# Selective scan regrouped: four states by 32 channels on the partitions, input products on GpSimd, output products on VectorE

## The edit

A tile of the scan now holds 4 states of 32 channels instead of one state of 128 channels; there are 64 tiles as there were 64 scans. Delta and delta times x are written to DRAM once (4 transfers) and read back 16 times, each time with 32 channels repeated on the four partition groups. One matmul now gives the B rows of 4 states, and one the C rows, good for 4 tiles each. The decay rates are rearranged once by 16 small matmuls. Per tile GpSimd makes the product with B (from SBUF), ScalarE the Exp, now into PSUM, VectorE the scan and then the product with C, read from PSUM; TensorE sums all 64 products, with a matmul that folds the four states to 32 rows. The Fourier units have 2 PSUM banks instead of 4, ScalarE copies both their parts out, and the sums that combine them are on GpSimd instead of VectorE. The softplus is done in pairs.

```diff
+        self.a_rep = sb("decay_rates", [128, 64])
+        self.rows = nc.dram_tensor("scan_rows", (4, 128, 2 * L), F32)
...
 def l1_inputs
+    def sync(sp, S):
+        for i in range(4):
+            yield 40 + i
+            sp.wait_ge(S["du"], i + 1)
+            sp.dma_start(m.rows[i, :, :].rearrange("p (a n) -> p a n", a=2), m.work[:, C_ROWS + 2 * i:C_ROWS + 2 * i + 2, :]).then_inc(m.moved[f"out{i}"], 16)
...
 def l1_core
+    DA_PS, C_PS, B_PS, SUM_PS, UNIT_PS = (0, 1), (2, 3), 4, 5, (6, 7)
+    def sync(sp, S):
+        for q in range(4 * len(PHASES)):
...
+            rows = m.rows[i, 32 * b:32 * b + 32, :].unsqueeze(0).to_broadcast([4, 32, 2 * L])
+            sp.dma_start(m.work[:, pair[0]:pair[1] + 1, :].rearrange("p a n -> p (a n)"), rows).then_inc(m.moved[f"in{buf}"], 16)
...
     def tensor(pe, S):
+        def add(first):
+            for i in range(first, first + 2):
+                pe.wait_ge(S["hc"], i + 1)
+                q = slice(32 * (i % 4), 32 * (i % 4) + 32)
+                nc.tensor.matmul(m.ps[SUM_PS][q, :], m.T("ident_st"), hc(i), start=(i % 32 < 4), stop=(i % 32 >= 28)).then_inc(S["summed"], 1)
...
     def scalar(a, S):
+                if i >= 2:
+                    a.wait_ge(S["h"], i - 1)
+                nc.scalar.activation(da_of(i)[:, :], m.s(pair_of(i)[0]), ACT.Exp, scale=m.a_rep[:, c:c + 1]).then_inc(S["da"], 1)
...
     def vector(v, S):
+        def product(i):
...
+            nc.vector.tensor_tensor(hc(i), h_of(i), m.ps[C_PS[i // GROUP % 2]][:, :], ALU.mult).then_inc(S["hc"], 1)
+        for i in range(TILE_COUNT):
...
+            nc.vector.tensor_tensor_scan(h_of(i)[:, s], da_of(i)[:, s], dbu_of(i)[:, s], 0.0, ALU.mult, ALU.add).then_inc(S["h"], 1)
+            if i:
+                product(i - 1)
-            nc.vector.tensor_tensor(two(C_DBU), two(C_DU + 2 * e), m.ps[B_PS[i % 2]][:, :].unsqueeze(1).to_broadcast([128, 2, L]), ALU.mult).then_inc(S["dbu"], 1)
-                nc.vector.tensor_tensor_scan(m.s(C_HS[i % 2] + k)[:, s], m.s(C_DA + 2 * (i % 2) + k)[:, s], m.s(C_DBU + k)[:, s], 0.0, ALU.mult, ALU.add).then_inc(S["h"], 1)
...
     def gpsimd(g, S):
-            nc.gpsimd.tensor_tensor(hc(i), two(C_HS[i % 2]), m.s(C_CS + i % 2).unsqueeze(1).to_broadcast([128, 2, L]), ALU.mult).then_inc(S["hc"], 1)
+                nc.gpsimd.tensor_tensor(dbu_of(i), m.s(pair_of(i)[1]), m.s(C_BREP + i // GROUP % 2), ALU.mult).then_inc(S["dbu"], 1)
+            for unit in evens(i - LEAVE, ("conv", "time")):
+                combine(unit)
+            for unit in evens(i - FINISH, ("conv",)):
+                finish(unit)
```

More of the change, by code:

```diff
@@ L113 @@
 W_FIRST = WAT["inp"][0]
+REPS = ((6, 7), (73, 74), (10, 11), (12, 13), (14, 15), (16, 17))
+MOVES = tuple(f"out{i}" for i in range(4)) + tuple(f"in{i}" for i in range(len(REPS)))
 class Sems(dict):
@@ L163, in __init__ @@
         self.stores = Sems(nc, ctx, "stored")
-        for names, group in ((LOADS, self.loads), (range(2), self.stores)):
+        self.moved = Sems(nc, ctx, "moved")
+        for names, group in ((LOADS, self.loads), (range(2), self.stores), (MOVES, self.moved)):
             for name in names:
@@ L347, in vector @@
         link(nc.vector.tensor_tensor(pc, pc, sm[:, 1:5], ALU.add))
-        link(nc.vector.tensor_scalar(sm[:, 23:87], sm[:, 23:87], -1.0, None, ALU.mult))
+        nc.vector.tensor_scalar(sm[:, 23:87], sm[:, 23:87], -1.0, None, ALU.mult).then_inc(S["decay"], 1)
     def scalar(a, S):
@@ L368, in tensor @@
         last.then_inc(S["projected"], 1)
+        yield AT + 59
+        pe.wait_ge(S["decay"], 1)
+        pe.wait_ge(m.loads["tables"], 16)
+        rates = sm[:, 23:87].rearrange("p (a g r) -> p a g r", a=4, r=4)
+        for b in range(4):
+            for r in range(4):
+                last = nc.tensor.matmul(m.ps[5][32 * r:32 * r + 32, 16 * b:16 * b + 16], m.T("ident")[:, 32 * b:32 * b + 32], rates[:, :, :, r], start=True, stop=True)
+        last.then_inc(S["decay_rows"], 1)
     def gpsimd(g, S):
@@ L911 @@
 C_TH = (2, 32)
+delta_of = lambda m, i: m.s(C_ROWS + 2 * i)
+du_of = lambda m, i: m.s(C_ROWS + 2 * i + 1)
 def l1_inputs(nc, m):
@@ L1005, in scalar @@
         nc.scalar.preload_act_table_set(LN_EXP)
[L1006 to L1011, removed]
+        for pair in ((0, 1), (2, 3)):
+            for i in pair:
+                a.wait_ge(S["sp_in"], i + 1)
+                nc.scalar.activation(m.s(C_T + i), m.s(C_T + i), ACT.Exp).then_inc(S["sp_exp"], 1)
+            for i in pair:
+                a.wait_ge(S["sp_exp"], i + 1)
+                nc.scalar.activation(m.s(C_T + i), m.s(C_T + i), ACT.Ln, bias=m.small[:, 122:123]).then_inc(S["sp_ln"], 1)
         for k in range(2):
@@ L1089, in l1_core, with tile_of @@
     sq = xc
-    two = lambda slot: m.work[:, slot:slot + 2, :]
-    hc = lambda i: two(C_HC[i % 2])
-    STEPS = [(e, n) for e in range(2) for n in range(NS)]
     HALF = L // 2 + 1
-    B_PS, C_PS, SUM_PS = (0, 1), 2, 3
-    POOL_STEPS = [i for i in range(len(STEPS) - 4) if i % 3 == 1]
-    vector_adds = lambda end: sum(i not in POOL_STEPS for i in range(end))
+    DA_PS, C_PS, B_PS, SUM_PS, UNIT_PS = (0, 1), (2, 3), 4, 5, (6, 7)
+    TILE_COUNT, GROUP = 64, 4
+    GROUPS = TILE_COUNT // GROUP
+    PHASES = [(k, e) for k in range(2) for e in range(2)]
+    def tile_of(i):
+        ph, ng, b = i // 16, i % 16 // 4, i % 4
+        k, e = PHASES[ph]
+        return k, e, ng, b
+    rep_no = lambda i: 4 * (i // 16) + i % 4
+    last_tile = lambda q: 16 * (q // 4) + 12 + q % 4
+    pair_of = lambda i: REPS[rep_no(i) % len(REPS)]
+    loaded = lambda i: (m.moved[f"in{rep_no(i) % len(REPS)}"], 16 * (rep_no(i) // len(REPS) + 1))
+    hs = (m.s(C_H[0]), m.s(C_H[1]), m.s(C_H[2]))
+    hcs = (m.s(C_HC[0]), m.s(C_HC[1]), m.hd[:, :], m.xd[:, :])
+    dbu_of = lambda i: m.s(C_DBU + i % 8)
+    h_of, hc = (lambda i: hs[i % len(hs)]), (lambda i: hcs[i % len(hcs)])
+    da_of = lambda i: m.ps[DA_PS[i % 2]]
     units = ([("conv", o, part) for o in range(4) for part in ("odd", "even")]
@@ L1127, in l1_core @@
     order += [(CHAN, 0, 2), (CHAN + 1, 0, 2), (CHAN, 2, 3), (CHAN + 1, 2, 3), (CHAN, 3, 4), (CHAN + 1, 3, 4)]
-    order += [x for i in range(CHAN + 2, TIME) for x in cut(i, 2)]
-    order += [x for i in range(TIME, len(units)) for x in cut(i, 2)]
+    order += [x for i in range(CHAN + 2, len(units)) for x in cut(i, 2)]
     closes = lambda x: x[2] == len(products(x[0]))
+    LEAVE, FINISH = 1, 3
     def operands(unit, first, end):
         kind = units[unit][0]
+        free = [("unit_out", unit - 1, unit - 2, LEAVE + 1)] if unit >= 2 and first == 0 else []
         if kind == "chan":
-            return [("xc", end, 2 * end - 1, 2)]
+            return free + [("xc", end, 2 * end - 1, FINISH + 3)]
         if kind == "time":
-            return [("unit_out", CHAN + end, CHAN + end - 1, 1)]
-        return []
+            return free + [("unit_out", CHAN + end, CHAN + end - 1, LEAVE + 2)]
+        return free
     cost = lambda x: (x[2] - x[1]) * width[units[x[0]][0]]
@@ L1143, in l1_core @@
     plan = []
-    for i in range(len(STEPS)):
+    for i in range(TILE_COUNT):
         plan.append([])
-        share = total * min(1, (i + 1) / (len(STEPS) - 1))
-        while todo and spent + cost(todo[0]) / 2 <= share and all(ended[u_] + lag <= i for _, _, u_, lag in operands(*todo[0])):
+        share = total * min(1, (i + 1) / (TILE_COUNT - 8))
+        while todo and spent + cost(todo[0]) / 2 <= share and all(ended.get(u_, i) + lag <= i for _, _, u_, lag in operands(*todo[0])):
             x = todo.pop(0)
@@ L1152, in l1_core @@
                 ended[x[0]] = i
-    assert not todo and not plan[-1], (todo, plan[-1])
-    ends = [[x[0] for x in p if closes(x)] for p in plan]
+    assert not todo, (todo, plan[-1])
+    LAST = TILE_COUNT + FINISH
+    ends = [[x[0] for x in p if closes(x)] for p in plan] + [[] for _ in range(LAST)]
+    evens = lambda i, kinds: [x for x in ends[i] if i >= 0 and units[x][0] in kinds and units[x][2] == "even"] if i >= 0 else []
+    def sync(sp, S):
+        yield 0
+        for q in range(4 * len(PHASES)):
+            k, e = PHASES[q // 4]
+            i, b, buf = 2 * e + k, q % 4, q % len(REPS)
+            sp.wait_ge(m.moved[f"out{i}"], 16)
+            if q < len(REPS):
+                if buf >= 2:
+                    sp.wait_ge(m.moved[f"out{buf - 2}"], 16)
+            else:
+                sp.wait_ge(S["dbu"], last_tile(q - len(REPS)) + 1)
+                sp.wait_ge(S["da"], last_tile(q - len(REPS)) + 1)
+            rows = m.rows[i, 32 * b:32 * b + 32, :].unsqueeze(0).to_broadcast([4, 32, 2 * L])
+            pair = REPS[buf]
+            sp.dma_start(m.work[:, pair[0]:pair[1] + 1, :].rearrange("p a n -> p (a n)"), rows).then_inc(m.moved[f"in{buf}"], 16)
@@ L1156, in tensor @@
     def tensor(pe, S):
         yield 0
[L1159 to L1179, removed]
+        def c_rows(g):
+            _, e, ng, _ = tile_of(GROUP * g)
+            if g >= 2:
```

(141 more changed lines are left out.)

90 lines of the change are left out of this document (23 added, 67 removed).

## The program it belongs to

```python
def _mamba_branch(xz, ...):                       # twice: forward and reversed
    x, z = jnp.split(xz, 2, axis=1)               # 256 channels each
    x = silu(_causal_dwconv(x, conv_w, conv_b))
    delta = softplus(... + dt_bias)               # [b, 256, l]
    A = -jnp.exp(A_log)                           # [256, 16]
    dA = jnp.exp(jnp.einsum('bdl,dn->lbdn', delta, A))
    dBu = jnp.einsum('bdl,bnl,bdl->lbdn', delta, Bm, x)
    _, hs = lax.scan(lambda h, ab: (ab[0] * h + ab[1],) * 2, 0, (dA, dBu))
    y = jnp.einsum('lbdn,bnl->bdl', hs, Cm) + Dp * x
    return y * silu(z)
xf = jnp.fft.fftn(x, axes=(-2, -1))               # the Fourier path
xc = silu(conv5(concat(xf.real, xf.imag)) + fft_conv_b)
x_out = jnp.fft.ifftn(complex(*split(xc)), axes=(-2, -1))
```

## Baseline

| what | value |
|---|---|
| times of the three runs | 569.51, 569.8, 575.71 us (median 569.8) |
| profiled execution, span of the slowest core | 573.0 us |
| spans of the 8 cores in it | 562.2 to 573.0 us |
| scans, first and last start | 237.5 and 412.3 us |
| VectorE busy from 260 to 400 us | 137.3 of 140 us |
| 64 scans on VectorE | 104.1 us busy |
| 32 products with B on VectorE | 38.8 us busy |
| 32 products with C on GpSimd | 80.8 us busy |
| 64 row matmuls (32 for B, 32 for C) | 28.0 us busy |
| 32 identity matmuls that sum | 40.1 us busy, 2 records each |
| matmuls of the Fourier units | 79.3 us busy |

### Its profile

One profiled execution on the slowest core, in us unless ns is written; L12 is line 12 of the kernel. 1 busy time (PEld: TensorE's weight loads), 2 busy tenths in 40 slices (PEclk: granted clock), 3 DMA queues, 4 the chain that ended last, 5 costly groups with the idle time before them and its releaser, 6 DMA issues. The chain is left out here.

```text
span 573.0 us, 7018 instructions; the slowest of 8 cores (562.2 to 573.0 us)
## 1 busy us (share of the span) xinstructions
PE 401.9 (70%) x2772; PEld 225.2 (39%) x2772; DVE 393.6 (69%) x582; ACT 192.8 (34%) x334; POOL 146.9 (26%) x70
## 2 busy tenths in 40 slices
PE   4941789759766593585775957859334588899895
PEld 1331344532412261452543513435111255567563
DVE  2189996880130289899999999999983335673663
ACT  3310002114313255444243334425214564354241
POOL 2146206000000034464645456664400000000000
PEclk9975689859755697696979788997656568788786
DMA  9991000000000000000000000000000000000000
GB/s 268 328 326 46 2 3 5 3 3 0 0 0 1 0 1 0 0 0 2 1 0 0 1 1 0 0 1 1 0 0 0 1 2 0 0 1 1 0 10 9
DMA packets 1780, 14.56 MB, mean 25 GB/s; under 512 B 202, under 2 KB 458, under 8 KB 1236
## 3 DMA queue, kind: packets, MB, share of 16 engines
q1 hardware_dynamic: 1748, 14.12, 7.6%
HBM read 13.85 MB, written 0.26 MB: 25 GB/s over the span
## 5 line engine op out<-in xcount | busy, mean ns | idle before, releaser
L1274 DVE TENSOR_TENSOR_SCAN work<-work 128x512 f32<-128x512 f32 x64 | 104.1, 1666 | 1.4 <-ACT work L1224 0.3
L1304 POOL TENSOR_TENSOR work<-work 128x1024 f32<-128x1024 f32 x32 | 80.8, 2525 | 84.2 <-DVE work L1274 81.1
L1187 PE MATMUL ps<-work 128*128 128x263 f32 (+1 forms) x224 | 61.4, 423 | 4.9 <-DVE work L1248 3.9
L1187 PEld LDWEIGHTS ps<-work 128*128 128x128 f32 x224 | 47.8, 215 | 17.3 <-DVE work L1248 4.7
L1224 ACT ACTIVATE work<-work,small 128x512 f32<-128x512 f32 x64 | 42.5, 712 | 35.2 <-DVE work L1274 30.3
L536 PE MATMUL ps<-work 32*32 32x32 f32 (+1 forms) x1768 | 30.3, 225 | 34.1 <-DVE work L635 14.4
L1521 PE MATMUL ps<-work,weights 128*128 128x256 f32 x160 | 47.9, 452 | 2.2 <-DVE work L1563 2.1
L1173 PE MATMUL ps<-work,tables 128*128 128x512 f32 x64 | 40.1, 713 | 9.9 <-POOL work L1304 9.9
L536 PEld LDWEIGHTS ps<-work 32*32 32x32 f32 x1768 | 26.3, 123 | 45.9 <-DVE work L635 15.4
L1521 PEld LDWEIGHTS ps<-work,weights 128*128 128x128 f32 x160 | 35.1, 226 | 12.9 <-issue 5.9
L1267 DVE TENSOR_TENSOR work<-work,ps 128x1024 f32<-128x1024 f32 x32 | 38.8, 1212 | 1.4 <-PE ps L1163 0.5
(11 more groups left out here) (332 smaller groups left out, 665.8 us busy)
## 6 DMA issues: line engine op xcount, KB each, us to landing
work<-in_fw_dram SPq DMA_DIRECT2D x1, 5120.0 KB, 26.6
weights<-in_w_dram SPq DMA_DIRECT2D x1, 3263.5 KB, 35.6
work<-in_time_dram SPq DMA_DIRECT2D x1, 1036.0 KB, 39.0
dft_chan_inv<-in_inv_dram SPq DMA_DIRECT2D x1, 1024.0 KB, 40.9
tables<-in_tab_dram SPq DMA_DIRECT2D x1, 781.0 KB, 9.1
work<-in_taps_dram SPq DMA_DIRECT2D x1, 768.0 KB, 7.1
weights<-in_w_dram SPq DMA_DIRECT2D x1, 555.0 KB, 10.8
work<-in_basis_dram SPq DMA_DIRECT2D x1, 384.0 KB, 11.7
```

The source lines that it names most:

```text
L1187: last = nc.tensor.matmul(bank(unit)[:, 0:width[units[unit][0]]], ps[j][0], ps[j][1], start=(j == 0), stop=(j == len(ps) - 1))
L1274: nc.vector.tensor_tensor_scan(m.s(C_HS[i % 2] + k)[:, s], m.s(C_DA + 2 * (i % 2) + k)[:, s], m.s(C_DBU + k)[:, s], 0.0, ALU.mult, ALU.add ...
L1304: nc.gpsimd.tensor_tensor(hc(i), two(C_HS[i % 2]), m.s(C_CS + i % 2).unsqueeze(1).to_broadcast([128, 2, L]), ALU.mult).then_inc(S["hc"], 1)
```

## On the chip

Slower: a run takes 1.2% more time than it did.

The changed kernel takes 576.2 us (median of 5 runs, 575.9 to 578.1); the kernel before, run beside it, 569.5 us (median of 5). The ratio is 1.012, with a 95% interval of 1.010 to 1.014: slower by a little over 1%. The forecast was 547 us.

What follows compares the result with a forecast made beforehand. TensorE was to bound the stage: 138 us of its work, plus 8 for the last eight tiles, 5 for DRAM and 6 for clock and detours, about 157 for 180 us; so 547 us, 530 to 572 8 times in 10.

Steps and rivals of the forecast that it cites:

- the one that moved the bound to TensorE and added up TensorE's work: In the changed scan stage, TensorE takes over as bound from VectorE, with 138 us of work in a stage of about 157.
- 19 us for everything else: Added to TensorE's work: 8 us for the last eight tiles, 5 for the DRAM trip, 6 for slow clock and ScalarE's detours.
- VectorE bounds the kernel before, and its scans are held up behind GpSimd's product: Scan stage before: VectorE busy 19.76 of 20 us; scans 2.34 us alone, 3.28 when they begin during GpSimd's product.
- The rival that the scan stays shut out: Scan still blocked while GpSimd works, despite decay in PSUM: 64 tiles 190 us, kernel about 585; slower by over 1%, 0.14.
- A tile costs VectorE 1.79 us: VectorE per tile of the scan: 1.17 us a scan, about 0.62 a product; 115 us for 64 tiles.
- The first tile waits 5 us for the trip through DRAM: At the start of the stage, delta travels through DRAM and back before the first tile, adding 5 us.
- TensorE needs 138 us at the full clock: TensorE in the stage: 64 summing matmuls 60 us, Fourier units 68, 32 row matmuls some 10.
- 1.88 was reckoned: Two summing matmuls on TensorE, each of 512 columns at 0.94 us at the full clock; 64 of them 60 us.
- 6 us for a slow clock and for ScalarE's detours: Added to the stage: 6 us for a slow clock in parts and ScalarE's detours for the convolution units.
- A denser TensorE keeps its full clock: TensorE's clock, full in a dense stretch and 0.66 in a sparse one before, should stay full with denser work.

## Looking back

### Why the prediction was wrong

The change made the kernel 1.2% slower (576.2 us for 569.5), where 547 us, a gain of 4%, was forecast. The step that failed is the one that moved the bound to TensorE and added up TensorE's work, with 19 us for everything else. It took the busiest engine's sum, with these additions, as the length of the stage, and left out what that engine waits for in its own queue. The main cause of the measured outcome is such a wait: the matmul that writes the C rows for the next four tiles stood at the first tile of a group, where its PSUM bank is still read by VectorE's products of the group before, and all of TensorE's further work stood behind it. It cost 30.6 us of waiting on one core, and it closed a loop, TensorE's piece of a Fourier unit, ScalarE's copy, GpSimd's combining sums and next product, VectorE's scan and product, C rows, next piece, in which four tiles took 10.4 to 13.8 us for VectorE's 6.9 us of work. With that matmul moved two tiles later, and nothing else changed, the kernel took 544.7 us (ratio to before 0.957, interval 0.950 to 0.963). That this is within 3 us of the forecast is in part luck: the slow loads that the forecast left out are still in it, and TensorE's sum was too high.

Point by point:

- *VectorE bounds the kernel before, and its scans are held up behind GpSimd's product.* Right. Two scans had taken 2.34 us alone and 3.28 us when they met GpSimd's product; with the decays in PSUM all 64 take 1.22 us (1216 to 1225 ns on core 7), while GpSimd works beside them. The rival that the scan stays shut out did not happen, so the forecast slowdown through it is not what made the kernel slower. The "GPSIMD Engine Reference" ("Key points") of the Trainium skill names contention for VectorE instructions with two SBUF inputs. By that rule a scan with one input in PSUM runs free, and the trace agrees.
- *A tile costs VectorE 1.79 us.* Right: 1.71 us from one scan to the next where nothing is waited for. VectorE's busy time fell by 66.8 us over the kernel. Nearly all of it came back as idle time: 64.2 us before the scans, where 1.4 had been.
- *The first tile waits 5 us for the trip through DRAM.* Too small, and it overlooked the tiles behind it. The first scan came 27.7 us after the last common instruction on the median core, not 16.5, and on the profiled core the next three scans came 5.0 us apart and not 1.7, since each load kept only a quarter of the transfer engines busy (102 GB/s). With each load issued as four, for 32 partitions each, the rate was 247 GB/s and the kernel took 565.0 us, 11.2 less. That alone does not give the forecast back: it is the second cause. Another 3.3 us on the median core came ahead of all this, where the forecast had nothing; their cause was not looked for.
- *TensorE needs 138 us at the full clock.* The sum was too high in one term: two summing matmuls, which now fill 32 rows each, mostly take 1.05 us together at a granted clock of 1.00 (1.25 us at 0.81) where 1.88 was reckoned, up to 27 us less for the 64. That errs to the other side. Once the C-row wait was gone TensorE did bound a part of the stage (busy for 34.99 of 35 us in one stretch, on a core with a granted clock of 0.80), but not on every core.
- *6 us for a slow clock and for ScalarE's detours.* Mis-sized, as part of the failed step: at the convolution and time units VectorE stood still for up to 5.7 us, because GpSimd waits in order for the unit ahead of the next products. Emitting those sums later gave 1.7 us alone, which is within the noise, but 19.7 us on top of the split loads (565.0 to 545.3). With the slow loads the later sums had a price as well: ScalarE, whose closing steps were not moved with them, waited 21.3 us for them. So that order is one link of the loop; to break the loop at either link is enough once the loads are fast (545.3 us there, 536.0 with the C rows moved instead, in runs from 525.2 to 538.0), but only moving the C rows pays with the slow loads.
- *A denser TensorE keeps its full clock.* Half right: in the changed kernel the granted clock was 0.86 from 271 to 428 us, where the kernel before had 0.87 from 240 to 400 us, so the clock is not what made it slower. In the kernel with the C rows moved, a core with TensorE busy for 28.25 of 30 us had 1.00, and another of the same die, busy for 29.99 of 30, had 0.81.

### What to carry to other kernels

Where work is spread over five in-order queues, the busiest engine's sum is only a lower bound: for each instruction that waits for another engine, ask what stands behind it in its queue, and follow the waits until they close a loop. An instruction whose result is not needed for four tiles, but whose buffer comes free late, belongs where the buffer is surely free, not at the head of the group. When one of several edits gives nothing, try it with the others before dropping it: here GpSimd's later sums gained 1.7 us alone, 19.7 us beside the split loads, and lost 17.6 us beside the moved C rows. And when work is moved in one queue, look at who waits for it in the others: ScalarE's steps behind these sums had kept their place.

A transfer that repeats rows should not have the repeat as its outermost dimension: look at the share of the transfer engines beside its rate (0.25 and 102 GB/s here, 1.04 and 247 GB/s with the repeat taken apart).

### What the hardware showed that was not expected

Two summing matmuls of 32 output rows, to neighbouring groups of 32 PSUM partitions, can run side by side. On the profiled core of the changed kernel, where the profile shows them one by one, they start in the same instant and take 1.25 us for the pair, at a granted clock of 0.81:

```profile
298.89 0.72 PE L1232 MATMUL ps<-h_experts,tables 128*32 128x512 f32 x1
298.89 0.71 PE L1232 MATMUL ps<-x_experts,tables 128*32 128x512 f32 x1
299.43 0.70 PE L1232 MATMUL ps<-h_experts,tables 128*32 128x512 f32 x1
299.44 0.70 PE L1232 MATMUL ps<-x_experts,tables 128*32 128x512 f32 x1
```

Later a pair takes 1.05 us (at 312.4 us, granted clock 1.00), and a single summing matmul near the end of the stage 1.04 (at 422.4 us, again 1.00). Not every pair overlaps: in the kernel with the C rows moved, core 2 took 1.24 us and then 1.24 us more for the two that begin at 293.34 us. Why is not known.

And a TensorE that is busy without a pause was not granted the full clock on every core. These are windows of the kernel with the C rows moved, of core 1 and of core 3, both of the same die:

```profile
270.00:300.00 30.00, 28.25 (x108) 15.26 (x108) 24.38 (x29) 17.69 (x29) 22.01 (x22) 1.00 0.16 57
```
```profile
270.00:300.00 30.00, 29.99 (x101) 15.55 (x100) 23.61 (x28) 16.76 (x28) 22.13 (x22) 0.81 0.16 61
```

The granted clock is 0.81 on the core that is busy throughout, between the two levels of 1.2 and 2.4 GHz (0.5 and 1.0), and the other core, with the same work and more pauses, has all of it; which is cause and which effect the runs don't tell. Over the die the profile gives cores 0 and 1 a mean clock of 0.819 and 0.828 and cores 2 and 3 0.787 and 0.788. The Trainium skill ("TensorE: Matmul & The Clock Gate", "Part 1: The HAM clock gate") tells of a peak-current limit at 13/16 of the clock, for a whole die, once three of its cores run dense matmuls. The figure agrees (13/16 is 0.81); that it holds for the whole die does not, in this run it held for two cores of four. Core 7, on the other die, had 0.81 from 270 to 300 us and 1.00 from 330 to 360 us.
